# The Gram block of a CIN tower made in two row halves into two PSUM banks

**Profile.** One profiled execution on the slowest core, in us unless ns is written; L12 is line 12 of the kernel. 1 busy time (PEld: TensorE's weight loads), 2 busy tenths in 40 slices (PEclk: granted clock), 3 DMA queues, 4 the chain that ended last, 5 costly groups with the idle time before them and its releaser, 6 DMA issues.

```text
span 683.2 us, 9554 instructions
## 1 busy us (share of the span) xinstructions
PE 632.8 (93%) x2505; PEld 460.2 (67%) x2505; DVE 563.6 (82%) x1177; ACT 517.2 (76%) x1687; POOL 310.6 (45%) x277
## 2 busy tenths in 40 slices
PE   0459999999999999999999999999999999999998
PEld 0127777777777777777777777777777777775583
DVE  0536888989898989888888989898989888899790
ACT  3036888878787888887888878787888887897693
POOL 5878446373636363646446373636361313001500
PEclk9999999999999999999999999999999999999999
DMA  7425413131212222222313131222222200401000
GB/s 255 122 59 146 98 35 91 32 82 35 65 55 60 57 69 51 66 61 51 75 35 91 32 74 43 59 59 65 53 69 49 62 11 5 152 2 32 0 1 0
DMA packets 68075, 42.01 MB, mean 61 GB/s; under 512 B 49563, under 2 KB 52635, under 8 KB 67638
## 3 DMA queue, kind: packets, MB, share of 16 engines
q1 hardware_dynamic: 61666, 38.43, 20.8%
q0 software_dynamic: 5120, 1.29, 2.0%
q10 hardware_dynamic: 1236, 1.70, 0.8%
HBM read 38.16 MB, written 1.94 MB: 59 GB/s over the span
## 4 chain that ended last, share of the span: by engine, by line
PE 75%; DVE 15%; issue 2%; POOL 2%; ACT 1%; DMA 0%; DVEq 0%
PE l L553 18%; PE l L554 16%; PE l L555 16%; PE l L511 13%; DVE cur L451 7%; DVE acc L479 5%; PE gm L520 5%; DVE cur_lo L437 2%; POOL looked L310 1%; PE gm L589 1%; PE l L567 1%; PE gm L587 1%; PE gm L586 1%; DVE cur_lo L492 1%; PE et L501 1%
## 5 line engine op out<-in xcount | busy, mean ns | idle before, releaser
L384 ACT ACTIVATE prod<-l,e_tile 128x128 f32<-128x128 f32 x1536 | 458.0, 507 | 113.1 <-PE l L555 94.0
L553 PE MATMUL l<-w_lo,cur_hi 128*128 128x512 f32 (+1 forms) x640 | 304.9, 476 | 12.2 <-DVE cur_lo L437 10.6
L479 DVE SCALAR_TENSOR_TENSOR acc<-l,e_tile,acc 128x128 f32<-128x128 f32 x704 | 203.6, 342 | 63.4 <-PE l L555 58.7
L212 POOL TENSOR_TENSOR rows<-rows 117x512 f32<-117x512 f32 (+1 forms) x105 | 136.2, 1297 | 244.2 <-PE l L511 243.9
L554 PE MATMUL l<-w_hi,cur_lo 128*128 128x512 f32 (+1 forms) x640 | 247.2, 386 | 0.0
L555 PE MATMUL l<-w_hi,cur_hi 128*128 128x512 f32 (+1 forms) x640 | 246.8, 386 | 0.0
L451 DVE TENSOR_REDUCE cur<-prod 128x64 f32<-128x1664 f32 x128 | 239.9, 1875 | 0.1
L310 POOL DMA_INDIRECT looked<-table,idx x160 | 159.1, 994 | 36.2 <-issue 28.8
L553 PEld LDWEIGHTS l<-w_lo,cur_hi 128*128 128x128 f32 x640 | 120.4, 188 | 67.1 <-issue 17.0
L554 PEld LDWEIGHTS l<-w_hi,cur_lo 128*128 128x128 f32 x640 | 120.7, 189 | 45.5 <-issue 25.5
L555 PEld LDWEIGHTS l<-w_hi,cur_hi 128*128 128x128 f32 x640 | 120.3, 188 | 24.4
(11 more groups left out here) (43 smaller groups left out, 179.9 us busy)
## 6 DMA issues: line engine op xcount, KB each, us to landing
rows<-scratch SPq DMA_DIRECT2D x368, 78.0 KB
looked<-table,idx POOLq DMA_INDIRECT x160, 2.6
rows<-f SPq DMA_DIRECT2D x1, 2496.0 KB, 9.5
e_block<-e_tile SPq DMA_DIRECT2D x128, 9.8 KB
gram<-f SPq DMA_DIRECT2D x1, 1280.0 KB, 8.3
gram<-f SPq DMA_DIRECT2D x1, 1216.0 KB, 11.1
scratch<-looked SPq DMA_DIRECT2D x16, 72.0 KB, 2.3
wt<-w_top ACTq DMA_DIRECT2D x1, 768.0 KB, 4.5
```

Of the source, the lines that this page charges most:

```text
L212: product(rows[0:k, 2 + NC1 + m % 2, :], rows[0:k, group % 2, :], rows[0:k, 2 + c, :], ALU.mult).then_inc(made, 1)
L384: last = nc.scalar.activation(prod[:, par, :, r * FB + j], l2[k % RING][:, j * M:(j + 1) * M], ACT.Copy, scale=e_tile[:, i % 2, q, f:f + 1])
L479: nc.vector.scalar_tensor_tensor(total, part, scale, acc[:, a, :], ALU.mult, ALU.add).then_inc(dve_products, 1)
L553: nc.tensor.matmul(out, hi, w1_lo[:, cols], start=True, stop=False)
```

**Starting point.**

| what | value |
|---|---|
| median of 3 runs | 688.48 us (687.02 to 688.50) |
| the profiled execution's own time | 685.15 us |
| its span | 683.2 us |
| TensorE busy | 632.8 us (93%) |
| VectorE busy | 563.6 us (82%) |
| ScalarE busy | 517.2 us (76%) |
| Gram matmuls, line 520 | 44.9 us, 128 records, 432 ns each |
| Gram copies by ScalarE, line 368 | 32.5 us, 64 records, 508 ns each |

**Computes.**

```python
e = jnp.stack([tbl_0[ids[:, 0]], ..., tbl_38[ids[:, 38]]], axis=1)   # 512 x 39 x 16

def _L0_rec_ref(inputs, f0, f1, f2):
    x0 = inputs
    xk = inputs
    outs = []
    for W in [f0, f1, f2]:
        b, f, d = x0.shape
        g = xk.shape[1]
        z = jnp.einsum('bfd,bgd->bfgd', x0, xk).reshape(b, f * g, d)
        cur = jnp.einsum('bpd,pm->bmd', z, W)
        outs.append(cur)
        xk = cur
    return jnp.sum(jnp.concatenate(outs, axis=1), axis=-1)

z = _L0_rec_ref(e, L0_rec_f0, L0_rec_f1, L0_rec_f2)
h = jnp.concatenate([z.reshape(z.shape[0], -1), dense_ctx], axis=1)
h = jnp.maximum(h @ W_top1 + b_top1, 0.0)
h = jnp.maximum(h @ W_top2 + b_top2, 0.0)
y = h @ W_top3
```

**Patch.** The 128 rows of a tile are taken as two halves of 64 rows, four samples each. `e_block` holds 4 instead of 8 column ranges, and each range now serves one sample of the upper half and one of the lower half. Each half is multiplied by itself, 64 rows by 160 columns, into a bank of its own. The second bank is the one that also takes the turned embeddings, in its columns 0 to 159, while the Gram halves lie in columns 160 to 319 of both banks. One ScalarE copy reads both banks. Two waits are added on TensorE: a turn waits until the Gram copies made so far are done, and a Gram block waits until the turned embeddings have been copied out.

```diff
--- before.py
+++ after.py
@@ -47,6 +47,13 @@
 HALVES = 2
 HM = M // HALVES
 
+
+
+RT = 2
+KT = P // RT
+TS = TB // RT
+GRAM_COLS = slice(GT * (F + 1), GT * (F + 1) + TS * (F + 1))
+
 H1, H2 = 512, 256
 NDENSE = 16
 
@@ -94,9 +101,9 @@
         idx = sb("idx", [P, NG, LQ], I32)
         looked = sb("looked", [P, LOOKED, LQ, D])
 
-        const_sb = sb("const_sb", [P, P + TB])
+        const_sb = sb("const_sb", [P, P + TS])
         identity = const_sb[:, 0:P]
-        same_sample = const_sb[:, P:P + TB]
+        same_sample = const_sb[:, P:P + TS]
 
 
 
@@ -107,7 +114,7 @@
         cur_hi = sb("cur_hi", [P, 3, ROW], F32R)
         cur_lo = sb("cur_lo", [P, 3, ROW], F32R)
         e_tile = sb("e_tile", [P, 2, GT, FG])
-        e_block = sb("e_block", [P, 2, GT, TB, FG])
+        e_block = sb("e_block", [P, 2, GT, TS, FG])
 
         prod = sb("prod", [P, 2, M, SLICES])
         acc = sb("acc", [P, ACC, M])
@@ -138,9 +145,9 @@
         y_sb = late[0:1, 1536:2048]
 
         l2 = [ps(f"l2_{r}") for r in range(RING)]
-        et = ps("et")
         l1 = ps("l1")
-        gm = ps("gm")
+        gm2 = ctx.enter_context(nc.psum_tensor("gm2", [P, RT, BANK], F32))
+        gm, et = gm2[:, 0, :], gm2[:, 1, :]
 
         ids_in = sem("ids_in")
         consts_in = sem("consts_in")
@@ -252,12 +259,12 @@
             def load_block(group):
                 sp.wait_ge(e_tile_made, group + 1)
                 if group >= 2:
-                    sp.wait_ge(gram_done, (group - 1) * GT)
+                    sp.wait_ge(gram_done, (group - 1) * GT * RT)
                 else:
                     sp.wait_ge(block_zero, group + 1)
                 for b in range(TB):
                     at = slice(b * D, (b + 1) * D)
-                    sp.dma_start(e_block[at, group % 2, :, b, 0:F],
+                    sp.dma_start(e_block[at, group % 2, :, b % TS, 0:F],
                                  e_tile[at, group % 2, :, 0:F]).then_inc(block_in[group % 2], 16)
 
             write_rows(0)
@@ -361,12 +368,12 @@
                 nc.scalar.copy(cur_hi[:, group % 2, :], l1[:, :]).then_inc(hi_made, 1)
 
             def copy_gram(n):
-                act.wait_ge(gram_done, n + 1)
+                act.wait_ge(gram_done, RT * (n + 1))
                 if n == 0:
                     act.wait_ge(w1_lo_made, 2)
                     act.wait_ge(ws_made, 1)
-                nc.scalar.copy(gram[:, :, n * TB:(n + 1) * TB],
-                               gm[:, 0:TB * FG].rearrange("p (b f) -> p f b", f=FG)).then_inc(gram_copied, 1)
+                nc.scalar.copy(gram[:, :, n * TB:(n + 1) * TB].rearrange("p f (h b) -> p f h b", h=RT),
+                               gm2[:, :, GRAM_COLS].rearrange("p h (b f) -> p f h b", f=FG)).then_inc(gram_copied, 1)
 
             copy_e(0)
             copy_hi(0)
@@ -446,7 +453,7 @@
                 if h == 0:
                     dve.wait_ge(act_products, (n + 1) * NA)
                     dve.wait_ge(dve_products, (n + 1) * DVE_PER_TILE)
-                    wait(dve, gram_done, n - 1)
+                    wait(dve, gram_done, RT * (n - 1))
                 cols = slice(h * HM, (h + 1) * HM)
                 nc.vector.tensor_reduce(cur2[:, n % 2, cols],
                                         prod[:, n % 2, cols, :],
@@ -497,6 +504,7 @@
             def turn_e(group):
                 pe.wait_ge(a_in[group % 2], 16 * JC * (group // 2 + 1))
                 wait(pe, e_tile_made, group)
+                wait(pe, gram_copied, (group - 1) * GT - GRAM_LAG + 1)
                 for t in range(GT):
                     last = nc.tensor.transpose(et[:, t * FG:t * FG + F], rows[0:F, group % 2, t * P:(t + 1) * P],
                                                identity[0:F, 0:F])
@@ -517,9 +525,12 @@
                 if q == 0:
                     pe.wait_ge(block_in[i % 2], 16 * TB * (i // 2 + 1))
                 wait(pe, gram_copied, n)
-                nc.tensor.matmul(gm[:, 0:TB * FG], cur2[:, n % 2, :],
-                                 e_block[:, i % 2, q, :, :].rearrange("p b f -> p (b f)"),
-                                 start=True, stop=True).then_inc(gram_done, 1)
+                pe.wait_ge(e_tile_made, min(NG, (n + GRAM_LAG - 1) // GT + 2))
+                for h in range(RT):
+                    at = slice(h * KT, (h + 1) * KT)
+                    nc.tensor.matmul(gm2[:, h, GRAM_COLS], cur2[at, n % 2, :],
+                                     e_block[at, i % 2, q, :, :].rearrange("p b f -> p (b f)"),
+                                     start=True, stop=True).then_inc(gram_done, 1)
 
             def bank_is_free(k):
 
@@ -633,7 +644,7 @@
     one = np.where(k < SHIFTS, f * F + other, F * F).reshape(NC1, KC).T
     two = np.where((k < SHIFTS) & (k > 0), other * F + f, F * F).reshape(NC1, KC).T
     consts = np.concatenate([np.eye(P, dtype=np.float32),
-                             np.repeat(np.eye(TB, dtype=np.float32), D, axis=0)], axis=1)
+                             np.tile(np.repeat(np.eye(TS, dtype=np.float32), D, axis=0), (RT, 1))], axis=1)
     args = dict(
         ids=given("ids", ids.transpose(2, 1, 0, 3).reshape(P, NG, LQ)),
         bases=given("bases", np.repeat(begins[field], GB, axis=0).astype(np.int32)),
```

**Forecast.** The prediction took TensorE to bound the long stage: about 47 tiles saving 0.13 us each give 6 us, less 1 us for badly hidden weight loads, so 683.5 us, range 675 to 692.

**Effect.** Change in run time: +0.76%.

The changed kernel takes 692.41 us (median of 5 runs, 691.66 to 693.22), the kernel before 687.26 us (5 runs beside them, 684.96 to 688.50). The ratio is 1.0076, with a 95% interval of 1.0058 to 1.0095: slower by 5.2 us, under 1%. The two profiled executions, 685.15 us before and 692.41 us after, stand 7.3 us apart.

A forecast was written before the change was run, and what follows sets the result against it.

The forecast's parts named there:

- TensorE bounds the stage: Long stage of 16 groups of four tiles: TensorE bounds it, the Gram pair standing in the chain with 0.54 us.
- the passes start in program order: Gram block's four passes of about 0.135 us: only the middle two overlap, giving 0.41 us, 0.13 us saved.
- this whole overlap: Gram block: both halves overlap wholly, 47 x 0.27 = 12.7 us saved, 676 us; chance 0.2.
- The likeliest case: Gram blocks of about 47 tiles: 0.13 us saved each, 6 us, less 1 us for weight loads; 683.5 us.
- The switch between full and half rows: Around each 64-row Gram pair: no cost in the main sum; a possible 0.19 us each time only as a risk.
- the strongest way to slower: Matmul after the 64-row pair pays 0.19 us: a tile 0.60 instead of 0.54 us, 4 us more, 692 us; chance 0.25.
- weight loads that short passes hide badly: Gram block: weight loads of 0.19 us are badly hidden by a 0.135 us pass; 1 us taken off the saving.
- a change of tiling mode: TensorE at the 64-row pair: changing the tiling mode drains it, which would be the 0.19 us cost.
- what the fourth tile of a group saves: Before each new group, at TensorE's 0.71 us wait for cur_lo: this saving mostly becomes waiting, leaving about 47 tiles.

**Why the prediction was wrong.**

The main cause: the kernel went from 687.26 to 692.41 us because TensorE pays about 0.2 us when it goes from 128-row to 64-row matmuls and about 0.2 us again on the way back. That is about 0.4 us a tile, more than the 0.27 us that the overlap of the two halves saves. The sum of one block is read from the starts in the trace. The runs below bear out its totals; that the first 0.1 us of each switch is TensorE emptying is a reading of these starts, which no run tests by itself:

| part | full rows | two halves of 64 rows |
|---|---|---|
| to empty and load on the way in | 0 | 0.1 + 0.1 us |
| the passes | 0.54 us | 2 x 0.135 us, the halves together |
| to empty and load on the way out | 0 | 0.1 + 0.1 us |
| sum | 0.54 us | 0.67 us |

With everything else of the change kept and only the full 128 rows put back, the kernel took 686.84 us, the same as before the change. With the blocks of two tiles made together, so that two tiles share the way in and out, it took 681.53 us. With the halves pulled apart, so that a tile pays the way in and out twice, it took 733.94 us. The number of passes, the second bank and the added waits explain none of the slowdown.

Point by point:

- The prediction held that TensorE bounds the stage and that a block's time counts there. That was right: a group of four tiles became 0.54 us longer, 4 x 0.135 us.
- It held that the passes start in program order, so that of the four only the two in the middle run together and 0.13 us is saved. That step was wrong. The four passes start two by two, and with one half left out altogether the kernel took 692.79 us beside 692.41 us with both: the second half is free, and the overlap saves 0.27 us. The prediction had named this whole overlap too, with a chance of 0.2. The likeliest case leaned on the Trainium skill (TensorE: Matmul & The Clock Gate, "What overlaps and what doesn't"), by which matmuls start and end in program order. The trace agrees at most for whole matmuls: each fp32 matmul is recorded as two passes, and of two halves the first passes start together at 315.35 us and the second ones at 315.59, 0.24 us later.
- It put the switch between full and half rows at nothing in the sum of its likeliest case, 683.5 us. That is the step that turned the sign: measured, the way in and out cost 0.40 us a block. The price stood in the trace before: behind the turns, small transposes on 39 rows, the next matmul took 0.42 instead of 0.23 us, and this was named as the strongest way to slower, with 692 us and a chance of 0.25. Even there only the way out was charged (0.19 us). The way in lay inside the 0.37 us of the four turns, whose first load begins 0.31 us behind the start of a matmul that fills 0.23 us; how much of the 0.37 us it is, no run separates.
- That the rival's 692 us met the measured 692.41 us is in part luck. It took too little overlap and one switch of two, 0.60 us a block, where 0.67 us was measured, and its loss of 4 us comes near the 5.2 us of the medians, though 62 tiles at the measured 0.13 us would be 8.1 us.
- It took 1 us off for weight loads that short passes hide badly. With four short passes on full rows the block took 0.54 to 0.55 us, as with two long ones: there these loads cost nothing.
- The Trainium skill (TensorEngine Tiling (Array Packing), "Key Properties") says that a change of tiling mode, not just of tile, drains TensorE. The trace agrees: a load that else begins with the matmul ahead of it begins 0.1 us after that matmul's place in the chain has ended, on the way in and on the way out.
- It held that what the fourth tile of a group saves would turn into a longer wait for `cur_lo`. With a loss in place of a saving this did not apply: TensorE's bank now came to VectorE later (in the fourth tile VectorE stood idle for 0.25 us until it came, where its break had been 0.14 us), so the work on `cur_lo` moved back with it, and the wait stayed at 0.7 us.

From the first to the fifteenth group that waits for `cur_lo` the changed kernel's trace takes 7.5 us longer (519.6 after 512.2 us). The two profiled executions differ by 7.3 us, the medians by 5.2 us (4.0 to 6.5 by the interval). The runs of the kernel before spread more than those of the changed kernel (684.27 to 688.05 us in 13 runs, 691.66 to 693.22 in 5), and in part this goes with the granted clock (a share of full speed, the mean over an execution): of the 13, six with 0.99 took 687.09 to 688.05 us and four with 0.995 took 684.65 to 686.30 us. The profiled execution before, 685.15 us, had 0.995 as well, the changed kernel's runs 0.99 to 0.993. What the rest of the gap between 7.5 and 5.2 us is stays open.

**What to carry to other kernels.**

Here matmuls on half the rows gained only where several stood together. Count the changes between full-row and half-row work, here about 0.40 us for the way in and out, against what the overlap gives, here 0.27 us a block, and make enough blocks in one go that the switches are paid back (the blocks of two tiles sufficed). Look in the profile before the change for a matmul that already uses few rows, such as a small transpose, and read what the load ahead of it and the matmul behind it pay. A smaller busy time of the changed line says little when its cost falls on its neighbours.

**What the hardware showed that had not been expected.**

- Two fp32 matmuls on different halves of the rows ran wholly together: with one of them left out the block still took 0.47 us.
- No weight load was taken ahead across the change of rows: the load unit stood idle for 22.9 us ahead of the 64-row loads in the changed kernel, while ahead of full-row loads it began with the matmul before.
- With the blocks of two tiles made together, the second tile's two halves added 0.27 us (0.74 after 0.47 us), the time of two passes of 160 columns, so inside the half-row work the loads were hidden again.
